# Two pairs of PSUM banks for the sums of the last five edge groups

## The diff under test

Group 45 is now the first "paired" group. Steps 51, 52 and 53 sum the groups (45, 46), (47) and (48, 49); the loop has two steps fewer. Groups 45, 47 and 49 are summed in the two banks that the transposes used (free after step 49), groups 46 and 48 in the banks used so far. A group's products wait for the shares of the group two back instead of the last one. The dst rows get a second buffer with a semaphore for each, so their load may run one group ahead. In a step with two groups, the second group's products, carries and shares follow the first's on each engine.

```diff
-    summed_at = {s: g for g, s in sum_step.items()}
+    summed_at = {s: (g,) for g, s in sum_step.items() if s <= GE}
+    PAIRED = max(g for gs in summed_at.values() for g in gs) + 1
+    summed_at.update({GE + 1: (PAIRED, PAIRED + 1), GE + 2: (PAIRED + 2,), GE + 3: (PAIRED + 3, PAIRED + 4)})
     END = max(summed_at) + 2
...
-        drow = sa("drow", [P, EG], U16)
+        drow = sa("drow", [P, 2, EG], U16)
...
+        def sum_banks(g):
+            return TB if g >= PAIRED and (g - PAIRED) % 2 == 0 else CB
...
             def load_rows(g):
-                if g is not None:
-                    wait(sp, s_sel, tiles_to(g))
-                    sp.dma_start(drow[:, 0:nt(g) * P], ...).then_inc(dr_in, 16)
+                wait(sp, s_sel, tiles_to(g - 1) if g else 0)
+                sp.dma_start(drow[:, g % 2, 0:nt(g) * P], ...).then_inc(dr_in[g % 2], 16)
...
             def sum_tile(g, j):
...
                 pe.wait_ge(s_sel, tiles_to(g) + j + 1)
                 wait(pe, s_end, tiles_to(g) + j)
-                wait(pe, s_at, tiles_to(g))
-                pe.matmul(sums_at(j), sel[:, g % 2, j, :], mg[:, g % MGS, j, :], ...)
+                wait(pe, s_at, tiles_to(g) if g < PAIRED else tiles_to(g - 1))
+                pe.matmul(sums_at(g, j), sel[:, g % 2, j, :], mg[:, g % MGS, j, :], ...)
...
-                sum_tile(gc, 3)
+                for g in gc[0:1]:
+                    sum_tile(g, 3)
+                for g in gc[1:]:
+                    for j in range(nt(g)):
+                        sum_tile(g, j)
                 softmax_late(c)
...
-                finish_x1(before)
+                for g in before[0:1]:
+                    finish_x1(g)
+                for g in before[1:]:
+                    weights(g)
+                    invert(g)
+                    take_shares(g)
+                    finish_x1(g)
...
-                select(after)
+                for g in after:
+                    select(g)
                 combine(c, 0)
                 softmax_late(c)
```

More of the change, by code:

```diff
@@ L72, in gnn_kernel @@
             sum_step[g] = max(gs[-1] + 4 + i, sum_step.get(g - 1, 0) + 1)
-    summed_at = {s: g for g, s in sum_step.items()}
+    summed_at = {s: (g,) for g, s in sum_step.items() if s <= GE}
+    PAIRED = max(g for gs in summed_at.values() for g in gs) + 1
+    assert batches[-1][0] == GE - 2 and PAIRED == GE - 5
+    summed_at.update({GE + 1: (PAIRED, PAIRED + 1), GE + 2: (PAIRED + 2,), GE + 3: (PAIRED + 3, PAIRED + 4)})
     END = max(summed_at) + 2
@@ L228, in gnn_kernel, with sums_at @@
         COUNT0 = 2 * DX
-        def sums_at(j, rows=slice(0, P), width=DX):
-            return CB[j % 2][rows, (j // 2) * DX:(j // 2) * DX + width]
+        def sum_banks(g):
+            return TB if g >= PAIRED and (g - PAIRED) % 2 == 0 else CB
+        def sums_at(g, j, rows=slice(0, P), width=DX):
+            return sum_banks(g)[j % 2][rows, (j // 2) * DX:(j // 2) * DX + width]
         def sums1_at(g, j, rows=slice(0, P)):
@@ L284, in gnn_kernel @@
         s_sa = sem("softmax_act")
-        dr_in = sem("dst_row_loaded")
+        dr_in = sems("dst_row_loaded", 2)
         s_sel = sem("selections_built")
@@ L438, in load_rows @@
             def load_rows(g):
-                if g is not None:
-                    wait(sp, s_sel, tiles_to(g))
-                    sp.dma_start(drow[:, 0:nt(g) * P], tile_row(mirror_dram, g).partition_broadcast(P)).then_inc(dr_in, 16)
+                wait(sp, s_sel, tiles_to(g - 1) if g else 0)
+                sp.dma_start(drow[:, g % 2, 0:nt(g) * P], tile_row(mirror_dram, g).partition_broadcast(P)).then_inc(dr_in[g % 2], 16)
             def load_fresh(b):
@@ L467, in store_x1 @@
             def store_x1(g):
[L468 to L471, removed]
+                sp.wait_ge(s_xo, g + 1)
+                sp.dma_start(x1_edges[:, tiles_to(g):tiles_to(g + 1), :],
+                             xdst[:, tiles_to(g):tiles_to(g + 1), :]).then_inc(e_out, 16)
             load_src(0)
@@ L476, in _ @@
             for c in range(END + 1):
-                load_rows(summed_at.get(c + 1))
-                store_x1(summed_at.get(c - 1))
+                for g in summed_at.get(c + 1, ()):
+                    load_rows(g)
+                for g in summed_at.get(c - 1, ()):
+                    store_x1(g)
                 load_src(c + 1)
@@ L746, in sum_tile @@
             def sum_tile(g, j):
-                if g is None or j >= nt(g):
+                if j >= nt(g):
                     return
@@ L751, in sum_tile @@
                 wait(pe, s_end, tiles_to(g) + j)
-                wait(pe, s_at, tiles_to(g))
-                pe.matmul(sums_at(j), sel[:, g % 2, j, :], mg[:, g % MGS, j, :], start=True, stop=True).then_inc(s_sum, 1)
+                wait(pe, s_at, tiles_to(g) if g < PAIRED else tiles_to(g - 1))
+                pe.matmul(sums_at(g, j), sel[:, g % 2, j, :], mg[:, g % MGS, j, :], start=True, stop=True).then_inc(s_sum, 1)
             for c in range(END):
-                edges, gc = c < GE, summed_at.get(c)
-                before = summed_at.get(c - 1)
-                shared = before + 1 if before is not None else 0
+                edges, gc = c < GE, summed_at.get(c, ())
+                shared = max((g + 1 for g in summed_at.get(c - 1, ())), default=0)
                 node_half(c - 1, 1)
@@ L763, in _ @@
                 counts(c - 1, shared)
-                sum_tile(gc, 0)
+                for g in gc[0:1]:
+                    sum_tile(g, 0)
                 if edges:
@@ L770, in _ @@
                     pair(c, 0)
-                sum_tile(gc, 1)
+                for g in gc[0:1]:
+                    sum_tile(g, 1)
                 if edges:
@@ L776, in _ @@
                     pair(c, 2)
-                sum_tile(gc, 2)
+                for g in gc[0:1]:
+                    sum_tile(g, 2)
                 if edges:
@@ L902, in carry @@
             def carry(g, j):
-                if g is None or j >= nt(g) or tiles_to(g) + j == TILES - 1:
+                if j >= nt(g) or tiles_to(g) + j == TILES - 1:
                     return
@@ L908, in carry @@
                 act.wait_ge(s_z, 2 * (to + 1))
-                act.copy(mg[0:1, to % MGS, row, :], sums_at(j, slice(0, 1))).then_inc(s_end, 1)
+                act.copy(mg[0:1, to % MGS, row, :], sums_at(g, j, slice(0, 1))).then_inc(s_end, 1)
             lasts = {gs[-1]: b for b, gs in enumerate(batches)}
@@ L925, in _ @@
             for c in range(END):
-                gc = summed_at.get(c)
+                gc = summed_at.get(c, ())
                 softmax(c)
@@ L929, in _ @@
                 evict(c, 1)
-                carry(gc, 0)
+                for g in gc[0:1]:
+                    carry(g, 0)
                 evict(c, 2)
@@ L934, in _ @@
                 normalize_src(c + 1)
-                carry(gc, 1)
+                for g in gc[0:1]:
+                    carry(g, 1)
                 evict_pair(c, 1)
@@ L940, in _ @@
                 evict_pair(c, 2)
-                carry(gc, 2)
+                for g in gc[0:1]:
+                    carry(g, 2)
                 evict_pair(c, 3)
@@ L944, in _ @@
                     guess_rstd(c + 2, s_mom, s_lnv, s_guess, 0, LT)
-                carry(gc, 3)
+                for g in gc[0:1]:
+                    carry(g, 3)
+                for g in gc[1:]:
+                    for j in range(nt(g)):
+                        carry(g, j)
             def evict_x1(g):
@@ L1246, in select @@
             def select(g):
[L1247 to L1254, removed]
+                dve.wait_ge(dr_in[g % 2], 16 * (g // 2 + 1))
+                dve.wait_ge(s_sd, 12 * (batch_of[g] + 1))
+                wait(dve, s_sum, tiles_to(g - 1))
+                for j in range(nt(g)):
+                    k = tiles_to(g) + j
+                    v.tensor_scalar(sel[:, g % 2, j, :], drow[:, g % 2, j * P:(j + 1) * P], dcol[:, k:k + 1], excol[:, k:k + 1],
+                                    ALU.is_equal, ALU.mult).then_inc(s_sel, 1)
             def carried(g):
@@ L1260, in weights @@
             def weights(g):
[L1261 to L1268, removed]
+                dve.wait_ge(s_sum, tiles_to(g + 1))
+                dve.wait_ge(s_end, carried(g))
+                for par in range(2):
+                    n = len(range(par, nt(g), 2))
+                    if n:
+                        v.tensor_scalar(den[:, par, 0:n], sum_banks(g)[par][:, 0:2 * DX].rearrange("p (t d) -> p t d", d=DX)[:, 0:n, D],
+                                        1e-30, None, ALU.max).then_inc(s_den, 1)
             def dens(g):
@@ L1274, in invert @@
             def invert(g):
[L1275 to L1280, removed]
-            def take_shares(g):
[L1283 to L1288, removed]
-            def finish_x1(g):
[L1291 to L1296, removed]
+                dve.wait_ge(s_den, dens(g))
+                if nt(g) == ET:
```

(25 more changed lines are left out.)

## What the kernel has to compute

```python
h = jnp.maximum(_layernorm(x), 0.0)
x = x + L0(h, edge_attr, src, dst, w, w_r, att_w, loop_w)   # attention over the edges of each dst
h = jnp.maximum(_layernorm(x), 0.0)
x = x + L1(h, edge_attr, ...)                               # filtered messages, summed per dst

# L0
h = x @ w.T; rh = r_feat @ w_r.T
e = leaky_relu(s_src[src] + s_dst[dst] + s_rel)
ex = exp(e - segment_max(e, dst)[dst])
alpha = ex / segment_sum(ex, dst)[dst]
agg = segment_sum(alpha[:, None] * (h[src] + rh), dst)
h_out = relu(where(deg > 0, agg + h @ loop_w, h))
# L1
W = ssp(ssp(edge_attr @ w1.T + b1) @ w2.T + b2)
out = segment_sum((h[src] @ fc1_w.T) * W, dst)
```

## Baseline

| | |
|---|---|
| time, median of 3 runs | 1216.27 us (1216.06 to 1218.91) |
| profiled execution: its time, its span | 1213.82 us, 1212.0 us |
| PE busy, share of the span | 815.5 us, 67% |
| DVE (VectorE) | 935.5 us, 77% |
| ACT (ScalarE) | 751.5 us, 62% |
| POOL (GpSimd) | 765.4 us, 63% |

### One profiled run, no edit

The page is one execution under the profiler, slowest core; times in us unless marked ns, Lnnn a source line. Parts: engine busy times, 40 slices in busy tenths (PEclk is TensorE's granted clock), DMA queues, the critical chain, the costliest instruction groups (busy, mean ns, idle before and its releaser), DMA issues. The chain is left out here.

```text
span 1212.0 us, 21385 instructions
## 1 busy us (share of the span) xinstructions
PE 815.5 (67%) x5377; PEld 668.2 (55%) x5377; DVE 935.5 (77%) x3889; ACT 751.5 (62%) x1995; POOL 765.4 (63%) x810
## 2 busy tenths in 40 slices
PE   1488777878778787878785367776575666666630
PEld 1477667767677676677674245554454445444420
DVE  3788999999999999999986568887666666666620
ACT  0598787878777777877872157777555555545520
POOL 7577566565656656666500077777777777777774
PEclk9999999999999999999996569899878787878765
DMA  5278787777777877787754133333222222322210
GB/s 153 74 256 282 247 271 241 262 253 240 267 245 246 265 259 240 251 268 243 250 184 134 46 108 103 99 99 97 84 86 86 85 86 84 85 84 79 75 42 27
DMA packets 138726, 199.55 MB, mean 165 GB/s; under 512 B 23890, under 2 KB 94679, under 8 KB 138608
## 3 DMA queue, kind: packets, MB, share of 16 engines
q1 hardware_dynamic: 113392, 149.31, 37.9%
q0 software_dynamic: 25216, 48.88, 13.8%
HBM read 110.50 MB, written 90.42 MB: 166 GB/s over the span
## 5 line engine op out<-in xcount | busy, mean ns | idle before, releaser
L541 POOL DMA_INDIRECT xs<-in_x,gsrc x197 | 187.6, 952 | 163.3 <-ACT snorm L872 113.4
L571 POOL DMA_INDIRECT x1s<-x_rows,gx x197 | 190.9, 969 | 151.7 <-DMA x_rows<-xdst 92.0
L578 POOL DMA_INDIRECT out_x<-xdst,sidx x197 | 194.2, 986 | 60.0 <-issue 60.0
L547 POOL DMA_INDIRECT xdst<-in_x,gdst x197 | 189.6, 962 | 60.0 <-issue 60.0
L862 ACT ACTIVATE nnorm<-xn,nmr,rstd 128x128 f32<-128x128 f32 x392 | 160.4, 480 | 0.0
L890 ACT ACTIVATE hT<-bank 128x512 f32<-128x512 f32 (+1 forms) x198 | 111.7, 586 | 66.3 <-PE bank L631 60.7
L825 PE MATMUL bank<-msg,same 128*128 128x128 f32 x394 | 92.8, 322 | 88.0 <-ACT msg L973 83.6
L825 PEld LDWEIGHTS bank<-msg,same 128*128 128x128 f32 x394 | 71.0, 220 | 141.7 <-issue 139.7
L753 PE MATMUL bank<-mg,sel 128*128 128x129 f32 x394 | 92.3, 318 | 79.5 <-DVE sel L1253 51.1
L676 PE MATMUL bank<-src_w,hT 128*128 128x128 f32 x784 | 111.9, 288 | 23.5 <-DVE xn L1167 23.5
L1393 DVE BATCH_NORM_STATS2 stats<-x1s 128x6 f32<-128x128 f32 x197 | 42.9, 280 | 108.8 <-DMA x1s<-x_rows,gx 108.8
(11 more groups left out here) (196 smaller groups left out, 2252.5 us busy)
## 6 DMA issues: line engine op xcount, KB each, us to landing
xn<-in_x SPq DMA_DIRECT2D x49, 512.0 KB, 3.7
x_rows<-xn SPq DMA_DIRECT2D x49, 512.0 KB
out_x<-xn SPq DMA_DIRECT2D x49, 512.0 KB
edge_attr_transposed<-eaT SPq DMA_DIRECT2D x49, 256.0 KB, 4.9
drow<-mirrored_dst SPq DMA_DIRECT2D x98, 128.0 KB, 3.4
x_rows<-xdst SPq DMA_DIRECT2D x49, 256.0 KB
eaT<-edge_attr_transposed SPq DMA_DIRECT2D x49, 256.0 KB, 3.7
eab<-in_edge_attr SPq DMA_DIRECT2D x48, 256.0 KB
```

The source lines that it names most:

```text
L541: pool.indirect_dma_start(xs[:, b, t, :], None, x, bass.IndirectOffsetOnAxis(gsrc[:, k:k + 1], 0)).then_inc(got_src[b], 16)
L547: pool.indirect_dma_start(xdst[:, k, :], None, x, bass.IndirectOffsetOnAxis(gdst[:, k:k + 1], 0)).then_inc(got_dst[b], 16)
L571: pool.indirect_dma_start(x1s[:, r, t, :], None, x1_rows, bass.IndirectOffsetOnAxis(gx1[:, k:k + 1], 0)).then_inc(got_x1[r], 16)
L578: pool.indirect_dma_start(out, bass.IndirectOffsetOnAxis(sidx[:, k:k + 1], 0), xdst[:, k, :], None, bounds_check=N - 1, oob_is_err=False). ...
```

## Measured

Run time stayed within half a per cent, down by 0.33%.

| | before | after |
|---|---|---|
| time, median of 20 runs each | 1216.05 us (1209.55 to 1220.07) | 1212.30 us (1206.65 to 1216.87) |
| ratio, 95% interval | | 0.9967 (0.9954 to 0.9980) |
| profiled execution: its time, its span | 1213.82, 1212.0 us | 1212.25, 1210.2 us |

What follows compares the result with a forecast made beforehand. The tail's serial rounds of products and shares, then POOL's second layer, were taken to bound the kernel. Last rows at 689.1 instead of 694.64 save 5.5 us, 2.8 us transpose cost included: 1211.0 us, 8 in 10 between 1208.8 and 1213.5.

Steps and rivals of the forecast that it cites:

- The late transpose: TensorE, step 51: products of 46 go ahead of the softmax transpose, moving it from 664.34 to about 667.1; costs 2.8 us.
- The steps behind the transpose: VectorE, from the transpose to group 45's weights: 7.48 us as before, reaching 674.6.
- The rest: Tail from group 45's weights, 674.6, to last rows, 689.1; group 48 need not wait for 47's shares.
- Whole to the end: Second layer, paced by POOL, starts when the last rows are stored; the tail's 5.5 us should reach the end whole.
- No effect of the earlier loads ahead of the tail: Loop before step 50: it only gets its dst rows earlier, and nothing was expected from that.
- The other side: Products of 46 delay the transpose, later groups stay serial at 6.40 us: 2.8 us more, about 1219; chance of slower 0.05.

## Review

### Why the prediction was right

**The main cause.** In the last 40 us of the first layer, the edge groups were summed one after the other in one pair of PSUM banks, and a group's first product waited until VectorE had read the last group's sums. The wait is in the code because the next group's sums go to the same columns of the same banks. With a second pair, products run while VectorE still reads. From the last product of group 44 to the last edge rows the kernel before took 39.04 us and the changed one 33.11 us, with the same instructions on each engine and 14.66 us of TensorE work in both; TensorE's waits for VectorE's shares fell from 18.9 us in five to 9.1 us in one. With the banks alternating but one group to a step, as before, this tail was 28.81 us and the kernel took 1206.61 us against 1216.52 us: the banks make the gain, not the fewer steps. In both stretches TensorE's granted clock was 0.50, so the clock has no part in it.

A wider rule is only on a page: the Trainium skill, "PSUM — Partial Sum Buffer", section "PSUM bank collisions raise a hardware error", says that two engines must not access one bank in the same partitions at once. This case's trace agrees as far as it goes: after the change group 47's products, from 679.10 us, overlap the shares read from group 46's banks at 680.06 us, and they are in the other pair. No run here shows what an access to the same bank would do.

**Step by step.** Counted from the last product of group 44, the prediction put the end of the tail at 33.5 us (689.1 - 655.60) and the trace has 33.11. On the way:

- The late transpose. The prediction charged 2.8 us because group 46's products stand ahead of the last batch's softmax transpose on TensorE. From the last product of group 44 it was 8.74 us before and 11.28 after: 2.54 us. This is a net figure. With the transpose moved ahead of those products it stood at 6.64 us, so the products cost 4.64 us, and 2.10 us came back: group 45's products were done that much sooner, since they no longer wait for group 44's shares. That the price is real, and not hidden by something else, the same kernel shows: the tail fell to 29.51 us and the time to 1206.80 us; in the same set of runs a kernel with the changed kernel's tail (it loads the loop's dst rows as late as before) took 1210.70 us.
- The steps behind the transpose. VectorE was expected to need 7.48 us from it to group 45's weights, as before; it took 677.35 - 669.87 = 7.48 us.
- The rest. From the weights to the last edge rows 14.5 us were predicted and 14.35 us came (691.70 - 677.35); before it was 22.82 us. Group 48's first product followed the last of 47's by 1.16 us (682.58 to 683.74), without a wait for shares.
- Whole to the end. POOL paces the second layer and starts it when the rows are stored; its first gather moved with the tail, 1.82 us behind its end in both kernels (694.64 to 696.46, 691.70 to 693.52). From the first gather to the end of the span it was 515.5 us before and 516.7 after. With the second dst row buffer alone, whose second layer is that of the kernel before, it was 516.8 us, so this 1.1 us is no more than two executions of the same second layer differ by.
- No effect of the earlier loads ahead of the tail. With the second dst row buffer alone the kernel took 1215.59 us against 1216.52 us, ratio 0.9994 (0.9981 to 1.0007).

**What was off, a little.** The predicted time was 1211.0 us, the measured one 1212.3. The saving was foreseen as 5.5 us, the trace shows 5.93 in the tail, and the 20 runs gave 3.75, with an interval from 2.4 to 5.6 us (1216.05 times 0.0020 and 0.0046). Three measurements of kernels with this very tail gave 0.9967, 0.9948 (with the loop's loads as late as before) and 0.9955; 5.93 us would be 0.9951, which lies just outside the interval of the first (0.9954 to 0.9980). The other comparisons show the tail's gain whole: 5.82 us with the loop's loads late, 5.53 with the changed kernel measured again, 9.72 with the transpose moved, 9.91 with one group to a step, where the tails were 5.94, 5.92, 9.53 and 10.23 us shorter, with intervals of some 2.5 us to either side. So the first is probably low by scatter; this is argued and not shown, and a loss of a microsecond or so outside the tail isn't excluded. The prediction put its highest chance, 0.73, on a gain of over 0.3%; 0.33% came, with an interval from 0.20 to 0.46%, so that was met narrowly.

**The other side.** The prediction's strongest case against itself was that the transpose is held up while the later groups still go one by one, for 1219 us. Its first half happened, the 2.54 us above; its second didn't, since one wait for shares is left of five.

The order on TensorE is seen in the changed kernel: the row that the transpose turns was ready at 664.54 us, and the transpose started at 669.87, 0.70 us behind the start of the last product of group 46. The Trainium skill, "PSUM — Partial Sum Buffer", section "Engine vs sequencer instructions", says that matmuls start and complete in program order; the trace agrees.

### What to carry to other kernels

Where a short serial tail alternates between two engines over one buffer, a second buffer can turn the sum of both engines' rounds into the longer of the two: look for free banks there first. Here the first products of two groups in a row stood 6.40 us apart before (673.57 and 679.97), products and shares, and 4.64 us after (679.10 and 683.74), the products alone. Then look at what each engine's program order puts in front of the step that the longest chain starts from; here four products, 4.64 us, stood ahead of a transpose of 0.17 us behind which 7.48 us of VectorE work waited. Merging steps gained nothing here: with the same banks and one group to a step the tail was 4.30 us shorter (28.81 against 33.11 us).

### What the runs showed that was not expected

The tail repeats almost exactly, while the edge loop ahead of it doesn't. The three profiled executions with the changed kernel's tail had 33.11, 33.10 and 33.12 us, but their last product of group 44 started at 658.59, 663.89 and 660.12 us. So one pair of traces can't tell what a change did to the loop, and a saving is better read from a point inside the trace than from two spans. One pattern stays open: in all five traced executions of kernels with the second pair of banks the loop ended later (658.59 to 663.89 us) than in the two without it (655.15 and 655.60 us). The medians show no such cost, since in four of the five comparisons the time fell by what the tail lost, to within 0.4 us.

In the execution with the dst row buffer alone TensorE's mean granted clock over the first 650 us was lower than in the kernel before, 0.94 against 0.98 of the upper level (2.4 GHz), and it was busy 15 us longer; yet its loop ended no later (655.15 against 655.60 us). So these 15 us of slower products cost the loop nothing there. The same columns as above, that kernel first and then the kernel before:

```profile
0.00:650.00 650.00, 501.94 (x3799) 443.93 (x3799) 587.21 (x2596) 471.99 (x1328) 380.76 (x416) 0.94 0.72 238
```

```profile
0.00:650.00 650.00, 486.76 (x3799) 427.84 (x3799) 587.13 (x2593) 471.03 (x1327) 380.32 (x416) 0.98 0.73 238
```
